# Head attention of the second layer as one unrolled pipeline over 128 heads, with transposed Q and K projections

### What is the reference?

```python
xn = layer_norm(x, norm1_g, norm1_b) * (1 + scale_msa[:, None, :]) + shift_msa[:, None, :]
q = (xn @ Wq).reshape(B, N, H, D).transpose(0, 2, 1, 3)      # H = 16, D = 32
k = (xn @ Wk).reshape(B, N, H, D).transpose(0, 2, 1, 3)
v = (xn @ Wv).reshape(B, N, H, D).transpose(0, 2, 1, 3)
cos, sin = rope_cos_sin(N, D)
q = q * cos + rotate_half(q) * sin      # rotate_half(x) = concat(-x[..., 1::2], x[..., ::2])
k = k * cos + rotate_half(k) * sin
attn = jax.nn.softmax(jnp.einsum('bhnd,bhmd->bhnm', q, k) * D ** (-0.5), axis=-1)
out = jnp.einsum('bhnm,bhmd->bhnd', attn, v)
out = out.transpose(0, 2, 1, 3).reshape(B, N, C) @ Wo
x = x + gate_msa[:, None, :] * out
```

### What does the change do?

PC is no longer a loop over sequences but one unrolled sequence of 256 half steps (two a head, 128 heads), with 15 half steps ahead and 11 behind. The projections of Q and K give their result transposed (channels on the partitions, four heads at a time), with weights split once during PB and read back from device memory. The projections, the V projections and the output product become units of two half steps, put between the products of heads. The rotary permutation and the stacks of 96 rows are made by DMA (8 transfers a unit; 6 transfers for two heads of Q or K), the row of minus maxima comes from a 32 x 32 transpose on VectorE and 4 transfers. Row maxima, exponentials and low parts take two PSUM banks at a time; the high part is a second exponential on ScalarE for all tiles. Layer norm of the next sequence, its transposes and the residual of the last are spread over the half steps. PB, PD and PA keep their bodies but for a few loads and splits of weights.

```diff
+HALVES = 2 * H
+UNIT_START = {}
+for _n in range(B):
+    for _at, _unit in ((-15, ("q", 0)), (-13, ("k", 0)), (-11, ("v", 0)), (-9, ("q", 1)), (-7, ("k", 1)), (-5, ("v", 1)), (-3, ("v", 2)),
+                       (-1, ("v", 3)), (1, ("q", 2)), (3, ("k", 2)), (5, ("q", 3)), (7, ("k", 3))):
+        UNIT_START[HALVES * _n + _at] = (_unit[0], _n, _unit[1])
+    for _t in range(TT):
+        if _n + 1 < B:
+            UNIT_START[HALVES * (_n + 1) + 9 + 2 * _t] = ("o", _n, _t)
+UNIT_TURN = {UNIT_START[_at]: _i for _i, _at in enumerate(sorted(UNIT_START))}
+N_UNITS = len(UNIT_TURN)
+FIRST_HALF, LAST_HALF = -15, NP + 11
...
+        QT = [r(18944 + 1024 * i, S) for i in range(8)]
+        KT = [r(19456 + 1024 * i, S) for i in range(8)]
+        PTH = [r(at, 2, S) for at in (36864, 38912, 27136)]
+        PTL = [r(at, 2, S) for at in (37888, 39936, 28160)]
...
+                def stack(w, pair):
+                    G, half = pair // 2, pair % 2
+                    slot, rows = 2 * (pair % 4), 64 * half
+                    sp.wait_ge(c_ql, 2 * G + w + 1)
+                    since(sp, c_st, 4 * pair - 12)
+                    for copy in range(3):
+                        part = (0, 0, 1)[copy] if w == 0 else (0, 1, 0)[copy]
+                        for x in range(2):
+                            dst = (QT, KT)[w][slot + x][HD * copy:HD * copy + HD]
+                            src = NAT[rows + HD * x:rows + HD * x + HD, 2 * w + part, :]
+                            sp.dma_start(dst.bitcast(F32), src.bitcast(F32)).then_inc(c_stk[w][pair % 4], 16)
...
+                for at in range(FIRST_HALF, LAST_HALF):
+                    n, j = at // HALVES, at % HALVES
+                    if at % 2 == 0:
+                        E = at // 2 + 1
+                        if 0 <= E < NH:
+                            sp.wait_ge(c_mt, E + 1)
+                            for s in range(TT):
+                                sp.dma_start(QT[E % 8][96:97, P * s:P * s + P].bitcast(F32), MT[E % 2][s::32]).then_inc(c_row[E % 2], 16)
+                        E = at // 2 - 2
+                        if 0 <= E < NH:
+                            G, q = E // HG, E % HG
+                            sp.wait_ge(c_ocp, E + 1)
+                            sp.dma_start(den_rows[G % 2, q:q + 1, :], SLD[2 * HD:2 * HD + 1, :]).then_inc(c_den[q], 16)
+                        E = at // 2 - 3
+                        if 0 <= E < NH and E % HG == HG - 1:
+                            G = E // HG
+                            sp.wait_ge(c_deni, G + 1)
+                            sp.dma_start(inv_rows[G % 2].rearrange("q (p i) -> p q i", i=S // P), DENI[:, G % 2]).then_inc(c_denst, 16)
+                        for w, half, when in ((0, 0, 6), (0, 1, 8), (1, 0, 8), (1, 1, 8)):
+                            if j == when and 0 <= n < B:
+                                stack(w, 2 * (KC * n + 2) + half)
+                        for w, half, when in ((0, 0, 12), (1, 0, 12), (0, 1, 16), (1, 1, 16)):
+                            if j == when and 0 <= n < B:
+                                stack(w, 2 * (KC * n + 3) + half)
...
+                        unit = UNIT_START.get(at - 2)
+                        if unit and unit[0] in "qk":
+                            u = rotary(*unit)
+                            sp.wait_ge(c_uev, units_done(*unit))
+                            since(sp, c_add, u)
+                            for h in range(HG):
+                                for o in range(2):
+                                    at_o = HD * h + HD // 2 * (1 - o)
+                                    sp.dma_start(RP[at_o:at_o + HD // 2], RS_C[HD * h + o:HD * h + HD:2]).then_inc(c_perm, 16)
+                            G = u // 2 + 1
+                            if G < KC * B:
+                                load_qk_weights(u % 2, G % KC)
...
+                        pool.wait_ge(c_hi, at + 1)
+                        pool.tensor_tensor(PTL[at % 3], PE[at % 2], PTH[at % 3].bitcast(F32), ALU.subtract).then_inc(c_pl, 1)
...
+                def evacuate(unit):
+                    kind, n, i = unit
+                    dve.wait_ge(c_u, units_done(*unit))
+                    if kind in "qk":
+                        u = rotary(*unit)
+                        since(dve, c_ql, u - 1)
+                        dve.tensor_tensor(RT[u % 2], PS[:, 7, :], COS_T, ALU.mult).then_inc(c_cos, 1)
+                        since(dve, c_perm, 128 * u)
+                        dve.tensor_tensor(RS_C, PS[:, 7, :], SIN_T, ALU.mult).then_inc(c_uev, 1)
...
+                def add_rotated(u):
+                    dve.wait_ge(c_perm, 128 * (u + 1))
+                    dve.wait_ge(c_cos, u + 1)
+                    dve.tensor_tensor(RT[u % 2], RT[u % 2], RP, ALU.add).then_inc(c_add, 1)
+                def rotary_lo(u):
+                    dve.wait_ge(c_qh, u + 1)
+                    dve.tensor_tensor(NAT[:, 2 * (u % 2) + 1], RT[u % 2], NAT[:, 2 * (u % 2)].bitcast(F32), ALU.subtract).then_inc(c_ql, 1)
+                def maximum(E, i):
+                    dve.wait_ge(c_s, 2 * E + i + 1)
+                    if i == 0:
+                        since(dve, c_mt, E - 1)
+                    dve.tensor_reduce(MN[E % 2][:, 2 * i:2 * i + 2], PS[:, 0:2, :], AX.X, ALU.max, negate=True).then_inc(c_max, 1)
+                def max_row(E):
+                    dve.wait_ge(c_max, 2 * E + 2)
+                    since(dve, c_row[E % 2], 64 * (E // 2))
+                    dve.transpose(MT[E % 2][:], MN[E % 2][:].bitcast(F32)).then_inc(c_mt, 1)
...
+                def exponential(at):
+                    act.wait_ge(c_st, at + 1)
+                    since(act, c_pl, at - 1)
+                    if at == 0:
+                        act.wait_ge(res_done, TT * seq(PC, 0))
+                    act.activation(PE[at % 2], PS[:, 2 + 2 * (at % 2):4 + 2 * (at % 2), :], ACT.Exp, scale=SCALE1).then_inc(c_exp, 1)
+                def probs_hi(at):
+                    since(act, c_att, at - 2)
+                    act.activation(PTH[at % 3], PS[:, 2 + 2 * (at % 2):4 + 2 * (at % 2), :], ACT.Exp, scale=SCALE1).then_inc(c_hi, 1)
...
+                def unit_half(unit, half):
+                    kind, n, i = unit
+                    turn = seq(PC, n)
+                    if half == 0:
+                        since(pe, c_uev, units_done(*unit) - 1)
+                        if units_done(*unit) == 1:
+                            pe.wait_ge(y_rdy, KC * (turn + 1))
+                        if kind in "qk":
+                            pe.wait_ge(c_w["qk".index(kind)], 16 * (KC * n + i + 1))
+                        elif n == 0 and i == 0 and kind == "v":
+                            pe.wait_ge(w_split, 2 * W_FIRST[PD])
+                    out = PS[:, 7, :]
+                    for k in range(2 * half, 2 * half + 2):
+                        if kind == "q" and i == 0:
                             pe.wait_ge(xl_rdy, KC * turn + k + 1)
+                        if kind in "qk":
+                            w = W_QK["qk".index(kind)]
+                            mm = product(out, (w[:, 0, k], w[:, 1, k]), (XH[:, k], XL[:, k]), k == 0, k == KC - 1)
...
+                def scores(E, i):
+                    if i == 0:
+                        for w in range(2):
+                            pe.wait_ge(c_stk[w][E // 2 % 4], 96 * (E // 8 + 1))
+                    if E == 0 and i == 0:
+                        pe.wait_ge(tmp_rdy, TT * seq(PC, 0))
+                    since(pe, c_max, 2 * E + i)
+                    n, j = (2 * E + i - 4) // HALVES, (2 * E + i - 4) % HALVES
+                    if j in (11, 15) and n >= 0:
+                        pe.wait_ge(y_rdy, KC * (seq(PC, n) + 1) + (j - 7) // 2)
+                    for x in range(2):
+                        s = 2 * i + x
+                        mm = pe.matmul(PS[:, x, :], QT[E % 8][0:96, P * s:P * s + P], KT[E % 8][0:96], start=True, stop=True)
+                    mm.then_inc(c_s, 1)
+                def scores_t(at):
+                    E = at // 2
+                    if at % 2 == 0:
+                        pe.wait_ge(c_row[E % 2], 64 * (E // 2 + 1))
+                    if at == 0:
+                        pe.wait_ge(c_ones, 11)
+                    since(pe, c_hi, at - 1)
+                    for x in range(2):
+                        t = 2 * (at % 2) + x
+                        mm = pe.matmul(PS[:, 2 + 2 * (at % 2) + x, :], KT[E % 8][0:97, P * t:P * t + P], QT[E % 8][0:97], start=True, stop=True)
+                    mm.then_inc(c_st, 1)
+                def attend(at):
+                    E, i = at // 2, at % 2
+                    n, h = E // H, E % H
+                    if i == 0:
+                        since(pe, c_oadd, E)
+                    if h == 0:
+                        pe.wait_ge(c_uev, units_done("v", n, 2 * i + 1))
+                    pe.wait_ge(c_pl, at + 1)
+                    for x in range(2):
```

(135 more changed lines are left out.)

742 lines of the change are left out of this document (327 added, 415 removed).

### Where does the old version spend its time?

The page is one execution under the profiler, slowest core; times in us unless marked ns, Lnnn a source line. Parts: engine busy times, 40 slices in busy tenths (PEclk is TensorE's granted clock), DMA queues, the critical chain, the costliest instruction groups (busy, mean ns, idle before and its releaser), DMA issues.

```text
span 3307.8 us, 43126 instructions
## 1 busy us (share of the span) xinstructions
PE 3096.5 (94%) x14029; PEld 2355.0 (71%) x14029; DVE 1704.9 (52%) x3193; ACT 1323.9 (40%) x2341; POOL 1017.2 (31%) x775
## 2 busy tenths in 40 slices
PE   7999999999999999888888898989898899999998
PEld 4788876788888887665656565656565788888887
DVE  4344444422222224879796969797978532222221
ACT  1232322233233332647473848484747222222221
POOL 0010010011111111666575758585847000000000
PEclk9999999999999999999999999999999999999999
DMA  5312122311111111010101010101001411111100
GB/s 184 121 46 78 41 90 73 118 42 41 41 41 41 41 54 52 19 36 21 53 7 49 7 49 20 36 23 34 23 33 24 140 48 41 41 41 41 41 21 21
DMA packets 130508, 163.49 MB, mean 49 GB/s; under 512 B 40656, under 2 KB 57272, under 8 KB 130376
## 3 DMA queue, kind: packets, MB, share of 16 engines
q1 hardware_dynamic: 130376, 162.05, 14.9%
HBM read 127.88 MB, written 34.14 MB: 49 GB/s over the span
## 4 chain that ended last, share of the span: by engine, by line
PE 70%; DVE 19%; issue 5%; ACT 2%; DMA 2%; POOL 1%; SPq 1%; DVEq 0%; ACTq 0%; POOLq 0%
PE psum L1045 21%; PE psum L1047 20%; PE psum L1046 20%; DVE row_max_heads L756 7%; DVE pe_operands L745 3%; DVE work L771 2%; DVE pe_operands L798 2%; PE psum L1068 2%; PE psum L1094 2%; PE psum L1314 1%; PE psum L1296 1%; PE psum L1315 1%; DVE work L568 1%; DVE pe_operands L674 1%; POOL work L425 1%
## 5 line engine op out<-in xcount | busy, mean ns | idle before, releaser
L1045 PE MATMUL psum<-pe_operands 128*128 128x512 f32 x3200 | 1265.3, 395 | 37.1 <-DVE pe_operands L674 12.5
L1046 PE MATMUL psum<-pe_operands 128*128 128x512 f32 x3200 | 1251.8, 391 | 0.0
L1047 PE MATMUL psum<-pe_operands 128*128 128x512 f32 x3200 | 1251.6, 391 | 0.0
L453 POOL TENSOR_TENSOR pe_operands<-work,pe_operands 128x512 fp32r<-128x512 f32 x512 | 688.4, 1372 | 245.7 <-DVE pe_operands L798 128.2
L1045 PEld LDWEIGHTS psum<-pe_operands 128*128 128x128 f32 x3200 | 604.1, 189 | 186.8 <-DVE pe_operands L674 15.9
L674 DVE TENSOR_TENSOR pe_operands<-work,pe_operands 128x512 fp32r<-128x512 f32 x256 | 188.0, 734 | 1010.0 <-ACT pe_operands L944 1010.0
L1047 PEld LDWEIGHTS psum<-pe_operands 128*128 128x128 f32 x3200 | 603.7, 189 | 128.2
L1046 PEld LDWEIGHTS psum<-pe_operands 128*128 128x128 f32 x3200 | 605.0, 189 | 122.8
L425 POOL TENSOR_TENSOR work<-work 128x512 f32<-128x512 f32 x128 | 167.9, 1337 | 724.4 <-DVE work L701 403.2
L756 DVE TENSOR_REDUCE row_max_heads<-psum 128x1 f32<-128x512 f32 x512 | 336.9, 681 | 17.0 <-PE psum L1296 13.5
L1002 ACT ACTIVATE work<-psum 128x512 f32<-128x512 f32 x512 | 300.1, 617 | 36.1 <-PE psum L1306 35.4
(11 more groups left out here) (92 smaller groups left out, 2781.5 us busy)
## 6 DMA issues: line engine op xcount, KB each, us to landing
work<-in_x SPq DMA_DIRECT2D x16, 1024.0 KB, 6.4
work<-x_after_a SPq DMA_DIRECT2D x16, 1024.0 KB, 6.7
weight_stage<-in_W SPq DMA_DIRECT2D x64, 256.0 KB, 3.0
work<-x_after_b SPq DMA_DIRECT2D x16, 1024.0 KB, 5.6
work<-x_after_c SPq DMA_DIRECT2D x16, 1024.0 KB, 6.2
conditioning_weights<-in_Wc SPq DMA_DIRECT2D x6, 2048.0 KB, 11.5
work<-gates SPq DMA_DIRECT2D x32, 256.0 KB, 6.1
x_after_a<-work SPq DMA_DIRECT2D x8, 1024.0 KB, 4.4
```

What stands on the lines that cost most here:

```text
L453: pool.tensor_tensor(PTL[h % 2][:, t], PE[t], PTH[h % 2][:, t].bitcast(F32), ALU.subtract).then_inc(c_pl, 1)
L1045: pe.matmul(out, xh, wh, start=start, stop=False)
L1046: pe.matmul(out, xh, wl, start=False, stop=False)
L1047: return pe.matmul(out, xl, wh, start=False, stop=stop)
```

### How long did it take before?

| | |
|---|---|
| median of 3 runs | 3307.99 us (3306.98 to 3308.16) |
| span of the profiled execution | 3307.8 us (its own time lies in the range above) |
| PE busy | 3096.5 us, 94%, 14029 matmuls |
| DVE busy | 1704.9 us, 52% |
| ACT busy | 1323.9 us, 40% |
| POOL busy | 1017.2 us, 31% |
| DMA | 163.49 MB, mean 49 GB/s |

### Did it help?

Change in run time: +5.6%.

The changed kernel takes 3490.79 us (median of 4 runs) against 3308.07 us for the kernel before beside it: ratio 1.0555, 95% interval 1.054 to 1.057. It is 183 us slower, where 250 us less had been forecast. The span of the profiled execution is 3489.7 us.

The account below looks back on a forecast made before the run. VectorE bounded the old head phase; afterwards four queues at 90 to 105 us give 118 us a sequence. 8 x 118 = 944, plus 55 fill and 15 drain, is 1015 against 1265 us: 250 less, 3060 us predicted, range 2985 to 3190.

Parts of the forecast that it names:

- the bound of the kernel before: Head phase before the change: VectorE is the bound, busy 83%, at 155.6 us a sequence, about 1245 us for eight.
- What the change takes from VectorE: Head phase: stack copies and minus_max go, leaving VectorE at most 44 us of maxima plus some 50 a sequence.
- The engines' new load: Head phase, a sequence: GpSimd 88 us; ScalarE at most 79 us for exponentials plus about 25 of other work.
- The count of transfers: On the one DMA issuing queue, a sequence: about 80 one-row transfers and 200 larger ones.
- the price of an issue: On the one issuing queue: 0.22 us a one-row transfer, 0.43 us a larger one, 18 + 86 = 104 us a sequence.
- way to the other side: Head phase: bursts hold back maxima rows in the queue; 10.3 us a head, phase 1390 us, time 3430 us; slower 0.07.
- Filling and draining the pipeline: Ends of the head phase: about 55 us to fill and 15 to drain, against an estimated 20 before.

### Why was the prediction wrong?

The forecast was 3060 us, in a range of 2985 to 3190; measured were 3491 us against 3308 before.

The forecast took VectorE for the bound of the kernel before, at a pace of 155.6 us a sequence. The pace was read rightly; that VectorE sets it was not tested. VectorE was busy 83% of the head phase, and in the chain of work that ended last it has 42% of that phase and TensorE 39%. What the change takes from VectorE came nearly as forecast: its work fell from 129 to 103 us a sequence, where the forecast had 94.

The engines' new load was sized rightly too: GpSimd has 85 us a sequence (88 forecast) and ScalarE 84 us (104 forecast). With the transfers for the stacks and for the rotation both left out from the second sequence on, and every matmul, maximum and exponential kept, the kernel took 3106 us, with 122 us a sequence where the forecast had 118. The clock that TensorE was granted rose with it, from 0.85 to 0.97, so the clock is no rival cause.

The count of transfers was right: 280 a sequence forecast, and in the changed kernel 17.5 a head. The step that failed is the price of an issue, "about 80 one-row transfers at 0.22 us and 200 larger ones at 0.43 us, 18 + 86 = 104 us a sequence". Measured: 0.59 us for a stack or rotation transfer, 0.50 us for a row of minus maxima, 0.42 us for the one-row store of denominators that had taken 0.22 us before, and 0.04 us between two. With that gap an issue takes 0.60 us on average, 280 x 0.60 = 168 us a sequence; with about 7 us of waits this is the pace of the heads, 175 us.

The old prices were those of another kind of transfer: both came from transfers that read or write device memory, and the new ones are on-chip copies, from SBUF to SBUF. It was not that the old ones stood alone: where the queue had been idle for over 1 us, a rotation transfer still took 0.57 us and a row of minus maxima 0.50 us (medians, with the stack transfers left out), and a load of inverse rows behind another took 0.42 us in both kernels.

**The main cause of the slowdown is that the single issuing queue is full: it waits only 20 us in 600, and 280 issues at 0.60 us take 168 us a sequence, more than the 155.6 us of the kernel before.** Of the 182 us by which the profiled executions differ, 170 lie between the first and the last row maximum. Halving the bytes of the stack transfers changed nothing (3492 us), so it is the issues, not the data. Issuing 64 of the 280 transfers of a sequence from ScalarE in place of that queue gave 113 us back (rotation) or 85 us (rows of maxima).

The forecast's way to the other side put the blame on the order: bursts hold back the rows of maxima, and every head pays the row's issue and landing, 10.3 us a head and 3430 us. The time came close to that, but for another reason. In the changed kernel TensorE waited only 0.4 us a head for a row, where that way has 2.9 us more. With the rows issued from ScalarE, past all bursts, TensorE hardly waited for them (1.1 us in 600), and the kernel still took 3406 us, no better than with other transfers of like number moved.

A second term was missing: the serial chain of a Q or K unit (product, evacuation, eight issues of 0.63 us, 1.9 us of landing, before the next evacuation may write). In the changed kernel it costs nothing that shows beyond the issues: with the rotation transfers alone left out the chain was gone too, and the gain was 32 us a sequence, less than the 40 us of their 64 issues. With the stacks alone left out the queue was no longer full, and a head took 9.1 us instead of the 6.6 us that its issues need; half of the heads have such a unit. TensorE waited 92 us in 600 for these evacuations there; that the chain is what holds the 9.1 us is read from these waits and from no run of its own. The two removals alone gave 218 and 226 us, together 385 us, not 444. The two gains overlap: with both left out the queue waits half of the time, and VectorE, busy 87%, is near its own limit. How long a sequence would take by this chain if issues were free was not run on its own.

On the page DMA: Bandwidth & Descriptors of the Trainium skill, section Issuing engines are not separate DMA queues, initiating transfers on several engines only saves the sequencer's time for initiating, "which is usually small relative to the DMA itself". The first half agrees with these runs (landing did not shorten when ScalarE issued, it grew from 1.9 to 3.3 us); the second does not hold here, where an issue takes 0.59 us against 1.9 us to landing, and where 280 of them in order are the bound.

Filling and draining the pipeline were too dear in the forecast: it had 70 us for them against 20 us in the kernel before, 50 us more. Measured, the first maximum came 18 us later than before and the end 6 us sooner after the last one, 12 us more in all.

### What carries over to other kernels?

Count the issues of a queue as work of an engine: number times start-to-start time, and compare it with the pace wanted; bytes did not enter here (half the bytes in the largest group of transfers: the same time). Take the price from transfers of the same kind: here the prices of other kinds, 0.22 and 0.43 us, stood for 0.50 and 0.59 us, low by a factor of 2.3 and 1.4. Moving work from an engine at 83% to transfers pays only if the transfers are few: eight 16-partition copies to rotate one tile cost 5 us of queue, where the VectorE instructions on the tile take 0.7 us each.

### What did the runs show of the hardware that was not expected?

- The same store of one row of 2 KB to device memory took 0.22 us to issue in the kernel before, also right behind another such store or a load from device memory, and 0.42 us in the changed kernel, right behind the four transfers of a row of minus maxima. That the code is unrolled does not do it: in the run with those rows issued from ScalarE, with the same unrolled code, the store took 0.23 us after an idle queue, 0.28 us right behind a load of inverse rows, and 0.43 us right behind a stack transfer or a load of weights. What stands ahead in the queue counts.
- A 0.5 KB transfer (four partitions of 128 B) took 0.50 us to issue, a 64 KB one 0.59 us.
- Eight transfers issued from ScalarE hold its next instruction back: an issue takes 0.61 us there, and in 600 us ScalarE stood idle for 77 us before its copies of a head's output, with nothing shown to wait for but those issues.
- VectorE instructions with two SBUF inputs sometimes take up to 2.9 us for 0.65 us of work beside GpSimd's longer instructions; two that read PSUM do not (L899: 679 ns, maximum 683; the row maxima L925: 1224 ns, maximum 1227). The first two lines are of the changed kernel (ns minimum/median/maximum); the last two, from the run with the stack and the rotation transfers left out, are one such case, VectorE and GpSimd:

```profile
L918 DVE TENSOR_TENSOR rotary_T<-work,rotary_T x64: 647/650/2872, 1321.7 to 2662.9; 128x512 fp32r<-128x512 f32 x64
...
L899 DVE TENSOR_TENSOR work<-psum,work x64: 673/679/683, 1312.3 to 2643.9; 128x512 f32<-128x512 f32 x64
```

```profile
1897.70 2.73 DVE L920 TENSOR_TENSOR rotary_T<-work,rotary_T 128x512 fp32r<-128x512 f32 x1
...
1897.47 2.41 POOL L607 TENSOR_TENSOR pe_operands<-work,pe_operands 128x1024 fp32r<-128x1024 f32 x1 [0.72 <-ACT pe_operands L1153]
```

GpSimd ends at 1899.88 us and VectorE 0.55 us later, at 1900.43 us. The page SBUF — State Buffer of the Trainium skill, section SBUF: two separate sides, has an exclusive lock between a VectorE instruction with two SBUF inputs and a GpSimd one that reads SBUF, held for the whole instruction; this case agrees with it. With GpSimd's work merged into instructions of 2.4 us such a block gets longer: before, at 1.3 us an instruction, the longest for the like instruction (normalising a group of heads) was 1.7 us, after 2.8 us.
